# The head's products from scaled 16-bit halves, prepared in rounds 6 to 9 of the first chunk

## The diff under test

The head's matrix rows and the final state are scaled by powers of two and split into 16-bit halves in place of 4-byte ones. The work on the head's matrix leaves the set-up. VectorE finds each row's power and scales the rows in round 6 of the first chunk; TensorE transposes them in round 8, and multiplies a matrix of ones by a diagonal of the inverse powers, so that each partition holds all of them; ScalarE copies both from PSUM in round 9, and VectorE makes the low half. When a chunk's result is written, VectorE multiplies it by the inverse powers in an operation of its own, and then adds the bias as before. Declarations of tiles and semaphores are left out below.

```diff
@@ -23,6 +23,7 @@
     AHEAD = 6
     START_UP = 6
     HEAD_AT = LAST - 1
+    HEADT_AT = START_UP + 2
     assert IN == H and OUT == P and LAST == 4
     HALF = 0.5
 
@@ -47,6 +48,7 @@
     ROW_DOWN = 2.0 ** -13
     ROW_LEAST = 2.0 ** -60
     T0_UP = 2.0 ** TOP
+    H4_UP = 2.0 ** (TOP - 1)
 
     ctx = ExitStack()
     with ctx:
@@ -70,12 +72,12 @@
         w_lo = sb("w_lo", [P, L, HB, H], f16)
         a_hi = sb("a_hi", [P, HB, H], f32r)
         a_lo = sb("a_lo", [P, HB, H], f32r)
-        head_hi = sb("head_hi", [P, HB, OUT], f32r)
-        head_lo = sb("head_lo", [P, HB, OUT], f32r)
+        head_hi = sb("head_hi", [P, HB, OUT], f16)
+        head_lo = sb("head_lo", [P, HB, OUT], f16)
         xT_hi = sb("xT_hi", [P, HB, CH], f32r)
         xT_lo = sb("xT_lo", [P, HB, CH], f32r)
-        h4_hi = sb("h4_hi", [P, HB, CH], f32r)
-        h4_lo = sb("h4_lo", [P, HB, CH], f32r)
+        h4_hi = sb("h4_hi", [P, HB, CH], f16)
+        h4_lo = sb("h4_lo", [P, HB, CH], f16)
         tgt = [None] + [sb(f"tgt{l}", [P, 2, HB, CH]) for l in range(1, L)]
         g4 = sb("g4", [P, HB, CH])
         t0 = sb("t0", [P, HB, CH])
...
...
@@ -113,7 +124,7 @@
         Z_BANK = {2: 2, 3: 4, 4: 6}
         HEAD_BANK = 0
         SETUP_BANK = 0
-        BIAS_BANK, A_BANK, HEADT_BANK = 2, 4, 5
+        BIAS_BANK, A_BANK, HEADT_BANK = 2, 4, 0
         W_BANK = [3, 5, 7, 2, 3]
         A_BIAS_AT = 64
         COL_BANK = 1
...
@@ -246,6 +264,11 @@
                 nc.gpsimd.tensor_scalar(flat(back[:, p - LEAST, 2:L, :]), flat(row_pow[:, 2:L, :].bitcast(f32)),
                                         HALF * 2.0 ** (-p - 1), None, ALU.mult).then_inc(back_done, 1)
 
+            nc.gpsimd.memset(ones[:], 1.0).then_inc(head_diag_done, 1)
+            pool.wait_ge(head_pow_done, 2)
+            nc.gpsimd.tensor_scalar(head_diag[:], ident[:], head_pow[:].bitcast(f32), HALF * HALF / H4_UP, ALU.mult,
+                                    ALU.mult).then_inc(head_diag_done, 1)
+
         BACKS = TOP - LEAST + 2
 
         @block.tensor
@@ -330,18 +353,21 @@
             transpose_matrix(3)
             transpose_matrix(4)
             pe.wait_ge(w_lo_done[1], 1)
-            pe.wait_ge(head_rows_in, 16)
-            for k in range(HB):
-                last = nc.tensor.transpose(ps[:, HEADT_BANK, k * OUT:(k + 1) * OUT],
-                                           head_rows[:, k * P:(k + 1) * P], ident[:])
-            last.then_inc(head_T, 1)
             product_u(0)
             for l in range(2, L):
                 pe.wait_ge(w_full_done[l], 1)
             shared_columns(1)
             for l in range(2, L):
                 pe.wait_ge(w_lo_done[l], 1)
-            pe.wait_ge(head_lo_done, 1)
+
+            def transpose_head():
+                pe.wait_ge(headn_done, 1)
+                for k in range(HB):
+                    nc.tensor.transpose(ps[:, HEADT_BANK, k * OUT:(k + 1) * OUT],
+                                        headn_rows[:, k * P:(k + 1) * P], ident[:])
+                pe.wait_ge(head_diag_done, 2)
+                nc.tensor.matmul(ps[:, HEADT_BANK, HB * OUT:(HB + 1) * OUT], ones[:], head_diag[:], start=True,
+                                 stop=True).then_inc(head_T, 1)
 
             def layer(l, n):
                 w, parity = n % WAVES, n % 2
@@ -375,7 +401,12 @@
                         layer(l, n)
                 if c == 0 and i + 2 < LAST:
                     shared_columns(i + 2)
+                if s == HEADT_AT:
+                    transpose_head()
                 if 0 < c < NCH and i == HEAD_AT:
+                    if c == 1:
+                        pe.wait_ge(head_lo_done, 1)
+                        pe.wait_ge(head_back_done, 1)
                     head(c - 1)
                 if c + 1 < NCH:
                     if i == WAVES - AHEAD:
@@ -430,8 +461,6 @@
                 nc.scalar.copy(flat(w_full[:, l]), ps[:, W_BANK[l], :]).then_inc(w_full_done[l], 1)
             for l in range(2, L):
                 nc.scalar.copy(flat(w_hi[:, l]), ps[:, W_BANK[l], :]).then_inc(w_hi_done[l], 1)
-            act.wait_ge(head_T, 1)
-            nc.scalar.copy(flat(head_hi[:]), ps[:, HEADT_BANK, 0:HB * OUT]).then_inc(head_hi_done, 1)
             act.wait_ge(u_mm, 1)
             act.wait_ge(u_back_done, 2)
             act.wait_ge(back_done, BACKS)
@@ -476,6 +505,10 @@
                         high_part(s)
                 if s == 0:
                     keep_u(0)
+                if s == HEADT_AT + 1:
+                    act.wait_ge(head_T, 1)
+                    nc.scalar.copy(flat(head_hi[:]), ps[:, HEADT_BANK, 0:HB * OUT]).then_inc(head_hi_done, 1)
+                    nc.scalar.copy(head_back[:], ps[:, HEADT_BANK, HB * OUT:(HB + 1) * OUT]).then_inc(head_back_done, 1)
                 if s + 1 < LAST:
                     tanh_columns(s + 1)
                 if c + 1 < NCH:
@@ -567,12 +600,31 @@
             split_t0(0)
             for l in range(2, L):
                 weight_low(l)
-            dve.wait_ge(head_hi_done, 1)
-            nc.vector.tensor_tensor(flat(head_lo[:]), ps[:, HEADT_BANK, 0:HB * OUT], flat(head_hi[:]).bitcast(f32),
-                                    ALU.subtract).then_inc(head_lo_done, 1)
             dve.wait_ge(col_t, 1)
             column_h(1)
             dve.wait_ge(back_done, BACKS)
+
+            def scale_head():
+                dve.wait_ge(head_rows_in, 16)
+                nc.vector.tensor_reduce(head_max[:], head_rows[:], axis=AXES.X, op=ALU.max,
+                                        apply_absolute_value=True).then_inc(head_max_done, 1)
+                dve.wait_ge(head_max_done, 1)
+                nc.vector.tensor_scalar(head_guard[:], head_max[:], ROW_DOWN, ROW_LEAST, ALU.mult,
+                                        ALU.max).then_inc(head_guard_done, 1)
+                dve.wait_ge(head_guard_done, 1)
+                nc.vector.tensor_scalar(head_up[:], head_guard[:].bitcast(i32), EXPONENT, EXPONENT, ALU.bitwise_and,
+                                        ALU.bitwise_xor).then_inc(head_pow_done, 1)
+                nc.vector.tensor_scalar(head_pow[:], head_guard[:].bitcast(i32), EXPONENT, None,
+                                        ALU.bitwise_and).then_inc(head_pow_done, 1)
+                dve.wait_ge(head_pow_done, 2)
+                nc.vector.tensor_scalar(headn_rows[:], head_rows[:], head_up[:].bitcast(f32), None,
+                                        ALU.mult).then_inc(headn_done, 1)
+
+            def head_low():
+                dve.wait_ge(head_hi_done, 1)
+                dve.wait_ge(head_back_done, 1)
+                nc.vector.tensor_tensor(flat(head_lo[:]), ps[:, HEADT_BANK, 0:HB * OUT], flat(head_hi[:]),
+                                        ALU.subtract).then_inc(head_lo_done, 1)
 
             def split(l, n, high_here):
                 w, parity = n % WAVES, n % 2
@@ -621,16 +673,19 @@
                             out=g4[:, o, :], in0=tgt[LAST][:, n % 2, o, :], scalar=SUM_UP[-1], in1=g4[:, o, :],
                             op0=ALU.mult, op1=ALU.add).then_inc(sum_done, 1)
                         dve.wait_ge(sum_done, n + o + 1)
-                    nc.vector.tensor_scalar(h4_hi[:, o, :], g4[:, o, :], HALF, None, ALU.mult).then_inc(h4_hi_done, 1)
+                    nc.vector.tensor_scalar(h4_hi[:, o, :], g4[:, o, :], H4_UP, None, ALU.mult).then_inc(h4_hi_done, 1)
                     dve.wait_ge(h4_hi_done, HB * c + o + 1)
-                    nc.vector.scalar_tensor_tensor(out=h4_lo[:, o, :], in0=g4[:, o, :], scalar=HALF,
-                                                   in1=h4_hi[:, o, :].bitcast(f32), op0=ALU.mult,
+                    nc.vector.scalar_tensor_tensor(out=h4_lo[:, o, :], in0=g4[:, o, :], scalar=H4_UP,
+                                                   in1=h4_hi[:, o, :], op0=ALU.mult,
                                                    op1=ALU.subtract).then_inc(h4_done, 1)
 
             def write_y(c):
                 dve.wait_ge(y_mm, c + 1)
-                nc.vector.tensor_tensor(y_sb[:, c], ps[:, HEAD_BANK, :].rearrange("p (n o) -> p n o", o=OUT),
-                                        b_head_all[:].unsqueeze(1).broadcast_to([P, TPC, OUT]),
+                nc.vector.tensor_tensor(y_scaled[:], ps[:, HEAD_BANK, :].rearrange("p (n o) -> p n o", o=OUT),
+                                        head_back[:].unsqueeze(1).broadcast_to([P, TPC, OUT]),
+                                        ALU.mult).then_inc(y_scaled_done, 1)
+                dve.wait_ge(y_scaled_done, c + 1)
+                nc.vector.tensor_tensor(y_sb[:, c], y_scaled[:], b_head_all[:].unsqueeze(1).broadcast_to([P, TPC, OUT]),
                                         ALU.add).then_inc(y_done, 1)
 
             for s in range(TOTAL + LAST - 1):
@@ -652,6 +707,10 @@
                     column_h(s + 2)
                 if s == 0:
                     dve.wait_ge(b_head_in, 16)
+                if s == START_UP:
+                    scale_head()
```

(18 more changed lines are left out.)

## The computation

```python
x_emb = x @ W_in.T + b_in
Wsc = Ws * scales[:, None, None]
h0 = zeros((5, 2048, 256))
def step(h, _):
    pre = concatenate([x_emb[None], h[:-1]], axis=0)
    tgt = tanh(einsum('lbi,loi->lbo', pre, Wsc) + bs[:, None, :])
    return 0.5 * h + 0.5 * tgt, None
h_final, _ = scan(step, h0, None, length=30)
y = h_final[-1] @ W_head.T + b_head        # W_head: 128 x 256
```

## Baseline

| quantity | value |
|---|---|
| time, median of 3 runs | 881.0 us (880.99 to 881.02) |
| profiled execution, its own time | 880.46 us |
| its span | 878.7 us |
| TensorE products, busy | 863.3 us, 98% |
| TensorE weight loads, busy | 409.2 us, 47% |
| VectorE, busy | 677.3 us, 77% |
| ScalarE, busy | 724.6 us, 82% |
| chain that ended last, by engine | TensorE 95%, VectorE 3%, ScalarE 1%, DMA 1% |
| head products (line 365) | 96, mean 288 to 302 ns in the profile's three groups |

### Profiler output for the unedited kernel

How to read it: one execution, slowest core, us unless ns; L and a number is a source line. 1 busy time by engine, 2 the same in 40 slices (tenths; PEclk the granted TensorE clock), 3 DMA queues, 4 the chain that set the end, 5 groups by cost and what they waited for, 6 DMA issues and landing times.

```text
span 878.7 us, 11070 instructions
## 1 busy us (share of the span) xinstructions
PE 863.3 (98%) x4055; PEld 409.2 (47%) x4055; DVE 677.3 (77%) x745; ACT 724.6 (82%) x1000; POOL 6.8 (1%) x20
## 2 busy tenths in 40 slices
PE   6999999999999999999999999999999999999997
PEld 4544444444445444444445444444444544444444
DVE  6597778778797777777887778778778787777885
ACT  4479989898787988989787898989878798898983
POOL 3000000000000000000000000000000000000000
PEclk9799999999999999999999999999999999999998
DMA  3000000000000000000000000000000000000000
GB/s 129 1 1 1 1 1 1 1 25 1 1 1 12 1 1 1 1 1 24 1 1 1 13 1 0 1 1 1 1 1 0 5 9 1 1 1 1 1 1 13
DMA packets 6365, 5.63 MB, mean 6 GB/s; under 512 B 412, under 2 KB 6312, under 8 KB 6312
## 3 DMA queue, kind: packets, MB, share of 16 engines
q1 hardware_dynamic: 6144, 4.92, 1.8%
q10 hardware_dynamic: 168, 0.01, 0.0%
HBM read 3.88 MB, written 1.05 MB: 6 GB/s over the span
## 4 chain that ended last, share of the span: by engine, by line
PE 95%; DVE 3%; ACT 1%; DMA 1%; issue 0%; SPq 0%
PE ps L183 92%; PE ps L365 1%; ACT tgt L456 1%; DVE t_lo L592 1%; DMA x_rows<-in_r_x_dram 1%; PE ps L276 1%; PE ps L285 1%; DVE t_hi L590 0%; PE ps L316 0%; DVE row_max L495 0%; DVE tgt L586 0%; DVE t_lo L516 0%; DVE g L620 0%; ACT u_sb L409 0%; DVE row_up L501 0%
## 5 line engine op out<-in xcount | busy, mean ns | idle before, releaser
L456 ACT ACTIVATE tgt<-ps,bias,back 128x512 f32<-128x512 f32 x624 | 468.8, 774 | 109.7 <-PE ps L183 108.6
L592 DVE SCALAR_TENSOR_TENSOR t_lo<-tgt,t_hi 128x1024 f16<-128x1024 f32 x312 | 382.2, 1225 | 164.2 <-ACT t_hi L467 156.7
L183 PE MATMUL ps<-t_lo,w_hi 128*128 128x512 f16 x1264 | 480.2, 380 | 0.8 <-DVE t_lo L592 0.7
L183 PE MATMUL ps<-t_hi,w_hi 128*128 128x512 f16 x1264 | 480.2, 380 | 0.0
L183 PE MATMUL ps<-t_hi,w_lo 128*128 128x512 f16 x1264 | 480.0, 380 | 0.0
L183 PEld LDWEIGHTS ps<-t_lo,w_hi 128*128 128x128 f16 x1264 | 124.0, 98 | 151.0 <-DVE t_lo L592 1.7
L183 PEld LDWEIGHTS ps<-t_hi,w_lo 128*128 128x128 f16 x1264 | 123.7, 98 | 150.0 <-issue 1.1
L183 PEld LDWEIGHTS ps<-t_hi,w_hi 128*128 128x128 f16 x1264 | 123.7, 98 | 147.7 <-issue 0.8
L590 DVE TENSOR_SCALAR t_hi<-tgt 128x1024 f16<-128x1024 f32 x217 | 149.0, 687 | 5.7 <-ACT tgt L456 5.3
L456 ACT ACTIVATE tgt<-u_sb,bias 128x512 f32<-128x512 f32 x206 | 136.2, 710 | 0.1
L609 DVE SCALAR_TENSOR_TENSOR g<-tgt,g 128x1024 f32<-128x1024 f32 x99 | 120.6, 1218 | 1.3 <-ACT tgt L456 1.3
(11 more groups left out here) (68 smaller groups left out, 134.6 us busy)
## 6 DMA issues: line engine op xcount, KB each, us to landing
x_rows<-in_r_x_dram SPq DMA_DIRECT2D x4, 512.0 KB, 3.4
w_rows<-in_L_rec_Ws_dram SPq DMA_DIRECT2D x5, 256.0 KB, 5.6
out_dram<-y_sb SPq DMA_DIRECT2D x4, 256.0 KB, 2.2
w_in_rows<-in_L_rec_W_in_dram SPq DMA_DIRECT2D x1, 256.0 KB, 4.3
head_rows<-in_L_rec_W_head_dram SPq DMA_DIRECT2D x1, 128.0 KB, 5.6
b_head_all<-in_L_rec_b_head_dram SPq DMA_DIRECT2D x1, 64.0 KB, 5.2
w_scale<-in_L_rec_scales_dram ACTq DMA_DIRECT2D x1, 2.5 KB, 3.3
bias_rows<-in_L_rec_b_in_dram ACTq DMA_DIRECT2D x1, 1.0 KB
```

Of the source, the lines that this page charges most:

```text
L183: last = nc.tensor.matmul(out, w[:, k, cols], v[:, k, :], start=(start and k == 0 and i == 0), stop=(k == HB - 1 and i == len(ops) - 1), s ...
L456: nc.scalar.activation(tgt[l][:, parity, o, :], source, ACT.Tanh, bias=bias[:, 1 + l, o:o + 1], scale=scale).then_inc(tanh_done[l], 1)
L592: nc.vector.scalar_tensor_tensor(out=t_lo[l][:, parity], in0=t, scalar=T_UP[w], in1=t_hi[l][:, parity], op0=ALU.mult, op1=ALU.subtract).th ...
```

## On the chip

About level: a run takes 0.38% less time than it did.

The changed kernel takes 877.04 us (median of 7 runs, 876.63 to 877.62). The kernel before took 880.8 us beside it, so the ratio is 0.9962, with a 95% interval of 0.995 to 0.9974. The profiled execution of after took 877.62 us with a span of 875.8 us.

The account below looks back on a forecast made before the run. TensorE, busy for 98% of the span, was taken to bound the kernel. Inner heads -3.75 us, the end -0.4 us and preparation +0.5 us sum to -3.65 us, or 877.3 us, range 875.8 to 879.0.

Parts of the forecast that it names:

- The inner heads: TensorE's queue at three heads inside the rounds: 0.06 us a product with 16-bit halves, 1.25 us off each, 3.75 us together.
- The reason given: Head products on TensorE: with only 128 columns to stream, the weight load (0.19 us in 4 bytes, 0.10 in 16 bits) sets the pace.
- The end: Last head's second half and result writing: 1.1 us gained on 12 products, about 0.7 us paid for the multiplication, 0.4 us net.
- the first term: Last head's second half on TensorE: 12 products go from 2.43 us to 1.3 us, a gain of 1.1 us.
- The preparation on TensorE: Two transposes and one full-precision product added to TensorE in round 8, costing about 0.5 us.
- VectorE's part: VectorE's share of the new preparation, some 1.4 us, falls into idle time of 2.74 us.
- ScalarE's copies: Two copies on ScalarE, about 0.75 us, delay a t_lo that ends about 1 us before TensorE wants it; should fit.
- emptying the set-up: Removing the old preparation from the set-up gives nothing, because it lay beside other waits.
- The strongest rival: Head's 16-bit products still start every 0.11 us; 0.5 us and 0.7 us are paid: 882.2 us; slower was given 0.04.

## Looking back

### Why the prediction was right

The forecast was 877.3 us with a range of 875.8 to 879.0, and 877.04 us was measured. The cause of the gain is that a 16-bit product of 128 columns starts 0.055 us after the one ahead of it and a 4-byte one 0.11 us. With the four tiles of the head's halves in 16 bits and nothing else changed the kernel took 875.65 us; with the whole change but those tiles in 4 bytes it took 882.56 us, more than the 880.8 us of before. In the traces three inner heads give back 3.84 us and the end 0.66 us, and the preparation takes 0.45 us.

- The inner heads: forecast 1.25 us off each, from a spacing of 0.06 us in place of 0.11 (which makes 1.2 us for 24 products). Measured 1.28 us, 3.84 us for three. All of it reaches the time, since TensorE's queue sets the pace of the rounds and its waits for t_lo stayed at 0.7 us.
- The reason given, that the block load and not the columns set the pace of a 4-byte product: borne out as far as the columns go. A load lasts 0.19 us in 4 bytes and 0.10 us in 16 bits. The same 4-byte halves in six products of 512 columns, which stream as many columns with a quarter of the loads and leave the result transposed, took 876.18 us, with 1.60 us around an inner head in place of 2.84 us. Products of a single column on 4-byte blocks start 0.11 us apart as well. That it is the load, and not another cost of each 4-byte product, is likely but not shown.
- The Trainium skill, page "TensorE: Matmul & The Clock Gate", section "Weight-path perf modes — Fast Weight Load (FWL) and DoubleRow", says that the fast load is used for weights of 128 columns whose type is not FP32. The loads of these traces, 0.10 us in 16 bits against 0.19 us in float32r, fit with that; no run here shows whether the fast load is what makes the difference. The same page of the Trainium skill, section "Wait — 56ns, not 53.3ns?", gives 55.6 ns from start to start for 128 columns at the full clock, and the trace shows 0.055 us at a granted clock of 1.00.
- The end: forecast a gain of 0.4 us (1.1 us less for 12 products, 0.7 us more for the multiplication). Measured 0.66 us: 2.43 us became 1.09 us, and the multiplication cost 0.73 us with its gap. The step was right, but that the first term came this near is in part luck: the prediction took the 2.43 us as spacing alone, while the granted clock had fallen to 0.50 in most of them. At an unchanged clock the spacing gives 0.71 us (1.56 to 0.85 us for the 12 products before these); the other 0.63 us hang on when the clock fell. With the tiles alone in 16 bits it did not fall there, and the 12 took 0.86 us.
- The preparation on TensorE: forecast 0.5 us, measured 0.45 us. VectorE's part, forecast 1.4 us, took 1.24 us and fitted into its idle time. ScalarE's copies, forecast 0.75 us, took 0.54 us and held nothing up.
- That emptying the set-up gives nothing: right. From the transposes of x to the first column products it is 16.82 us before and 16.84 us after.
- The strongest rival, 882.2 us if 16-bit products were spaced like 4-byte ones, did not come; it is what the change costs without its narrow format, and the 882.56 us with 4-byte tiles shows that it was sized well, though its last 12 products, at a lower clock for longer (2.74 us in place of 2.43), have a part in that.

Not foreseen: the scaling and its preparation give no time of their own, they cost it. The narrow format alone, without scaling, was 1.39 us faster than the whole change. And the place of the preparation was not needed for speed: with the scaled preparation put back into the set-up, in an idle stretch of TensorE, four runs gave 873.37, 873.5, 876.24 and 876.5 us, all below the 876.63 us of the changed kernel's fastest run. The two faster ones go with a higher granted clock in the set-up, in the one that was traced; what raised it is open, since the kernel before also had 3 runs of 20 that were over 2.5 us below the rest.

### What to carry to other kernels

Where a product streams only as many columns as its weight block has, look at the distance between starts and at the load's duration: a 4-byte block may set the pace, and then either halves of 16 bits or wider products with fewer loads take the time out (the wide ones leave the result transposed, and turning it back was not priced here). Sum such changes by the queue of the engine that never waits: what enters it costs in full (0.45 us here), what lands in other engines' idle time costs nothing (1.24 us on VectorE). Before moving preparation out of a set-up, see whether the set-up has an idle stretch on that engine.

### What the runs showed of the hardware that was not expected

The granted clock in the set-up was worth more than the 0.45 us that the preparation takes of TensorE. In the changed kernel TensorE stood idle for 2.78 us until 25.05 us. The granted clock fell in that idle time (0.67 from 24.5 to 25.0 us) and was 0.50 (1.2 GHz) until about 34.9 us, although the engine was busy from 25.05 us on; 24 products of one column took 5.25 us. In the traced execution with the head's transposes inside the idle stretch the clock fell too, but only at about 26.2 us, in the middle of the column products, and it was back at 1.00 (2.4 GHz) by 30 us; the 24 products took 3.20 us.

At the end the clock falls as well, and the time of the last 12 products depends on when. In 4 bytes they took 2.43 us before and 2.74 us in the changed kernel with 4-byte tiles, where the clock fell sooner after their start. In 16 bits they took 1.09 us in the changed kernel, 1.48 us with the preparation in the set-up (0.50 from 866.0 us, ahead of all 12), and 0.86 us where only the tiles were changed and the clock stayed at 1.00.
